# Cross attention with a routed expert layer: the softmax shift on Pool, the split token doubled by a transfer, the bias of v folded into the output bias, and a new order on all engines

## The diff under test

The shift of each sequence (three small operations) is made by Pool in place of VectorE, in a buffer of its own for each of two slots. The token, split into a high and a low half, is written once by ScalarE and VectorE, and a transfer copies it to the place of the second expert's row; Pool's scatters of the second row wait for it. The bias of v is no longer added to v: a small product with Wo at the start adds its effect to the output bias, and the bare copy of v goes to ScalarE. The first load of W1 and those that follow are issued by ScalarE, no longer by Pool. The order of all engines is new: the transposed products of a group's first sequence stand in its own body and the values of its last sequence in the next, the places of the tokens are worked out in the middle of the body, and the eight scatters stand in the second half of Pool's body, with the shift of the fourth sequence between them.

```diff
         kb_col = sb("kb_col", [P, 1])
-        vb_row = sb("vb_row", [P, C])
+        vb_col = sb("vb_col", [P, 1])
+        vb_cols = sb("vb_cols", [P, C])
         ob_row = sb("ob_row", [P, C])
         wr_sb = sb("wr_sb", [P, RD])
...
 
         score_max = sb("score_max", [P, 2, HG, 4])
-        shift = sb("shift", [P, HG, 4])
+        shift = sb("shift", [P, 2, HG, 4])
         shift_part = sb("shift_part", [P, 2, P], F32R)
         shiftT = sb("shiftT", [2 * H, 2, P])
...
-        STAGES = ["ctxT", "attT", "wo", "k", "turn1", "kr0", "kr2", "kr1", "kr3", "xT", "turn2", "q", "v", "qr3", "qr0", "tokT", "qr2", "logits", "turn3", "qr1", "mixT", "turn4", "rank", "bias"]
+        STAGES = ["ctxT", "k", "attT", "turn1", "wo", "kr2", "kr3", "kr1", "kr0", "xT", "v", "q", "tokT", "turn2", "logits", "qr2", "qr3", "qr1", "qr0", "turn3", "rank", "mixT", "bias", "turn4"]
...
             if c < 0:
-                return PRE + turns
+                return PRE + ["bo"] + turns
...
-                     (vb_row[:, :], row(bv)), (ob_row[:, :], row(bo)), (wr_sb[:, 0:2], wr), (wr_sb[:, 2:RD], wg),
+                     (vb_col[:, :], bv.rearrange("(p a) -> p a", a=1)), (ob_row[:, :], row(bo)), (wr_sb[:, 0:2], wr), (wr_sb[:, 2:RD], wg),
...
+            def second_copy(g):
+
+                hold(sp, tok_low, g.n + 1)
+                sp.dma_start(pay[:, g.par, :, 1, 0:C], pay[:, g.par, :, 0, 0:C]).then_inc(token_twice, 16)
+
             def prologue(g, no):
                 load_ctx(g.plus(3), no)
                 k_diagonal(g, 4, no)
                 k_diagonal(g, 5, no)
                 q_diagonal(g, 4, no)
-                q_diagonal(g, 5, no)
+                k_diagonal(g, 6, no)
                 send_shift(g, 4, no)
-                k_diagonal(g, 6, no)
 
             def body(g, no, pre, post):
                 if not pre:
                     load_ffn()
+                q_diagonal(g, 1, no)
                 k_diagonal(g, 3, no)
+                send_shift(g, 1, no)
                 q_diagonal(g, 2, no)
-                send_shift(g, 1, no)
+                k_diagonal(g, 4, no)
+                if post:
+                    second_copy(g.plus(-1))
                 send_shift(g, 2, no)
                 q_diagonal(g, 3, no)
-                k_diagonal(g, 4, no)
                 k_diagonal(g, 5, no)
                 send_shift(g, 3, no)
                 q_diagonal(g, 4, no)
-                q_diagonal(g, 5, no)
+                k_diagonal(g, 6, no)
                 send_shift(g, 4, no)
-                k_diagonal(g, 6, no)
                 if pre:
                     load_ctx(g.plus(3), no)
 
             def tail(g, no):
-                pass
+                second_copy(g.plus(-1))
 
             bodies(sp, prologue, body, tail, (NG - 4) // 2)
...
-            def scatter(g, s):
+            def shifts(g, s):
+
+                q = Seq(g, s)
+                if not q.there:
+                    return
+                top = score_max[:, q.slot, :, :].rearrange("p m j -> p (m j)")
+                hold(pool, max_done, HG * q.b + HG)
+                pool.tensor_scalar(shift_part[:, q.slot, 0:H], top, CLAMP, floor_max, ALU.min, ALU.max)\
+                   .then_inc(shift_steps, 1)
+                pool.tensor_scalar(shift[:, q.slot, :, :].rearrange("p m j -> p (m j)"), top, CLAMP, floor_max,
+                                  ALU.min, ALU.max).then_inc(shift_steps, 1)
+                pool.wait_ge(shift_steps, 3 * q.b + 2)
+                pool.tensor_tensor(shift_part[:, q.slot, H:2 * H], shift[:, q.slot, :, :].rearrange("p m j -> p (m j)"),
+                                  shift_part[:, q.slot, 0:H].bitcast(F32), ALU.subtract).then_inc(shift_steps, 1)
+
+            def scatter(g, s, t):
 
                 hold(pool, route, ROUTE * g.n + ROUTE)
-                for t in range(TOP):
-                    pool.indirect_dma_start(
-                        rows, bass.IndirectOffsetOnAxis(ap=slot_at[:, g.par, s, t:t + 1], axis=0),
-                        pay[:, g.par, s, t, :], None, bounds_check=E * CAP + P - 1, oob_is_err=False)\
-                        .then_inc(scattered[g.par], 16)
+                if t:
+                    hold(pool, token_twice, 16 * g.n + 16)
+                pool.indirect_dma_start(
+                    rows, bass.IndirectOffsetOnAxis(ap=slot_at[:, g.par, s, t:t + 1], axis=0),
+                    pay[:, g.par, s, t, :], None, bounds_check=E * CAP + P - 1, oob_is_err=False)\
+                    .then_inc(scattered[g.par], 16)
...
-            for e in range(2):
-                pool.dma_start(w1_raw[:, e, :], w1_v[:, e, :]).then_inc(w1_loaded[e], 16)
-
-            def load_w1():
-
-                for e in range(2, E + 1):
-                    pool.wait_ge(w1_split, e - 1)
-                    pool.dma_start(w1_raw[:, e % 2, :], w1_v[:, e, :] if e < E else d1).then_inc(w1_loaded[e % 2], 16)
-
...
             def prologue(g, no):
-                pool.wait_ge(small_loaded, 16 * SMALL)
+                pool.wait_ge(stage_copied[no["bo"].bank], no["bo"].at + 1)
                 add_bo(g.plus(1))
-                pass
+                shifts(g, 4)
 
             def body(g, no, pre, post):
+                shifts(g, 1)
                 if pre:
                     rstd(0, g.plus(1))
+                if pre:
                     norm_x(g.plus(1))
                 if post:
                     rstd(1, g.plus(-1))
                 if pre:
                     add_bo(g.plus(1))
-                if post:
-                    scatter(g.plus(-1), 1)
-                    scatter(g.plus(-1), 0)
-                    scatter(g.plus(-1), 3)
-                    scatter(g.plus(-1), 2)
-                if not post:
-                    load_w1()
+                shifts(g, 2)
+                shifts(g, 3)
+                if post:
+                    scatter(g.plus(-1), 2, 1)
+                    scatter(g.plus(-1), 0, 1)
+                if post:
+                    scatter(g.plus(-1), 3, 1)
+                    scatter(g.plus(-1), 1, 0)
+                shifts(g, 4)
+                if post:
+                    scatter(g.plus(-1), 3, 0)
+                    scatter(g.plus(-1), 0, 0)
+                if post:
+                    scatter(g.plus(-1), 1, 1)
+                    scatter(g.plus(-1), 2, 0)
 
             def tail(g, no):
                 pass
                 rstd(1, g.plus(-1))
-                for s in range(G):
-                    scatter(g.plus(-1), s)
+                for t in range(TOP):
+                    for s in range(G):
+                        scatter(g.plus(-1), s, t)
 
             bodies(pool, prologue, body, tail)
...
         def _(act):
+            for e in range(2):
+                act.dma_start(w1_raw[:, e, :], w1_v[:, e, :]).then_inc(w1_loaded[e], 16)
             act.wait_ge(consts, IDENT_AT)
             act.copy(ident16[:, :], ident[:, :]).then_inc(consts_s, 1)
...
                 elif name[:2] == "qr":
                     act.copy(q_rows[:, g.par, int(name[2]), :], ps).then_inc(copied, 1)
+                elif name == "v":
+                    act.copy(v_sb[:, g.par, :, :, 0:D], ps.rearrange("p (s h d) -> p s h d", s=G, d=D))\
+                        .then_inc(copied, 1)
                 elif name == "tokT":
...
                 act.wait_ge(scattered[g.par], SENT * g.half + 16)
                 act.wait_ge(tok_ready, G * g.n + G)
-                act.copy(pay[:, g.par, :, :, 0:C // 2].bitcast(F16), twice(tok[:, :, :])).then_inc(tok_high, 1)
+                act.copy(pay[:, g.par, :, 0, 0:C // 2].bitcast(F16), tok[:, :, :]).then_inc(tok_high, 1)
 
             def router_exp(g):
...
+                if 1 <= e < E:
+                    act.wait_ge(w1_split, e)
+                    act.dma_start(w1_raw[:, (e + 1) % 2, :], w1_v[:, e + 1, :] if e + 1 < E else d1)\
+                       .then_inc(w1_loaded[(e + 1) % 2], 16)
                 act.wait_ge(w1_loaded[e % 2], 16 * (e // 2 + 1))
                 act.mul(w1_part[:, 0, e * FF:(e + 1) * FF], w1_raw[:, e % 2, :], WSCALE).then_inc(w1_high, 1)
...
                                        start=(h == 0), stop=(h == 1))
+                elif name == "bo":
+                    pe.wait_ge(vb_spread, 1)
+                    mm = pe.matmul(ps[:, 0:C], vb_cols[:, :], wo_sb[:, :], start=True, stop=True)
                 elif name == "attT":
                     pe.wait_ge(att_ready, G * g.n + G)
...
+                stage("bo", g.plus(1), no)
                 pe.wait_ge(v_padded, 1)
                 score(g, 4, 0, no)
                 score(g, 4, 1, no)
                 score(g, 4, 2, no)
                 score(g, 4, 3, no)
+                score(g, 5, 0, no)
                 turn(g, 4, no)
+                score(g, 5, 1, no)
+
+            def body(g, no, pre, post):
+                if pre:
+                    stage("ctxT", g.plus(1), no)
+                score(g, 1, 2, no)
+                values(g, -1, 0)
```

(205 more changed lines are left out.)

130 lines of the change are left out of this document (39 added, 91 removed).

## The program it belongs to

```python
def _L0_xattn_ref(query, key_value, Wq, bq, Wk, bk, Wv, bv, Wo, bo):
    q = (query @ Wq + bq).reshape(B, Nq, H, D).transpose(0, 2, 1, 3)
    k = (key_value @ Wk + bk).reshape(B, Nkv, H, D).transpose(0, 2, 1, 3)
    v = (key_value @ Wv + bv).reshape(B, Nkv, H, D).transpose(0, 2, 1, 3)
    attn = jnp.einsum('bhqd,bhkd->bhqk', q, k) * scale
    attn = jnp.clip(attn, -CLAMP, CLAMP)
    attn = jax.nn.softmax(attn, axis=-1)
...
    x = jnp.einsum('bhqk,bhkd->bqhd', attn, v).reshape(B, Nq, Cq)
    return x @ Wo + bo

def _hybrid_moe(x, Wr, br, Wg, bg, W1, b1, W2, b2, D1, d1b, D2, d2b):
    rp = jax.nn.softmax(x @ Wr + br, axis=-1)
    gp = jax.nn.softmax(t @ Wg + bg, axis=-1)
    vals, idx = jax.lax.top_k(gp, TOP_K)
    vals = vals / jnp.sum(vals, axis=-1, keepdims=True)
    cw = jnp.zeros((T, E), t.dtype).at[jnp.arange(T)[:, None], idx].add(vals)
    h = jax.nn.relu(jnp.einsum('td,edf->tef', t, W1) + b1)
    eo = jnp.einsum('tef,efd->ted', h, W2) + b2
    moe = jnp.einsum('te,ted->td', cw, eo).reshape(b, s, d)
    dense = jax.nn.relu(x @ D1 + d1b) @ D2 + d2b
    return rp[..., 0:1] * moe + rp[..., 1:2] * dense

x = x + _L0_xattn_ref(_layernorm(x), ctx_768, ...)
x = x + _L0_ffn_ref(_layernorm(x), ...)
```

## The kernel as it stood

| | us |
|---|---|
| median of 3 runs | 553.75 |
| the three runs | 552.54, 553.75, 556.57 |
| the profiled execution | 557.53 |
| its span in the trace | 555.5 |
| busy in the span: PE / PEld / DVE / ACT / POOL | 451.9 / 347.4 / 336.2 / 301.7 / 196.6 |

### One profiled run, no edit

How to read it: one execution, slowest core, us unless ns; L and a number is a source line. 1 busy time by engine, 2 the same in 40 slices (tenths; PEclk the granted TensorE clock), 3 DMA queues, 4 the chain that set the end, 5 groups by cost and what they waited for, 6 DMA issues and landing times.

```text
span 555.5 us, 15092 instructions
## 1 busy us (share of the span) xinstructions
PE 451.9 (81%) x4312; PEld 347.4 (63%) x4313; DVE 336.2 (61%) x1053; ACT 301.7 (54%) x758; POOL 196.6 (35%) x227
## 2 busy tenths in 40 slices
PE   2277778898879888888886279799999999999994
PEld 1144445555546555555554147698988888889994
DVE  4537778988888888888897174372333333333327
ACT  2225756747457475564662144565655555556662
POOL 7004104063280450823606004251444444454510
PEclk9968989999999999999999568898999999999998
DMA  5333542352333423423238410022222222222158
GB/s 130 133 69 75 134 118 42 74 129 45 75 88 61 113 53 70 110 57 87 59 66 225 57 22 25 16 69 50 55 62 66 60 60 71 69 63 64 44 182 272
DMA packets 78675, 46.15 MB, mean 83 GB/s; under 512 B 18036, under 2 KB 75074, under 8 KB 78642
## 3 DMA queue, kind: packets, MB, share of 16 engines
q1 hardware_dynamic: 73506, 34.84, 27.0%
q0 software_dynamic: 5136, 10.89, 6.1%
HBM read 17.77 MB, written 11.67 MB: 53 GB/s over the span
## 4 chain that ended last, share of the span: by engine, by line
PE 44%; DVE 19%; issue 16%; POOL 10%; SPq 5%; DMA 3%; ACT 2%; POOLq 0%; DVEq 0%; ACTq 0%
PE bank L1185 16%; PE bank L1173 11%; POOL routed_rows L590 6%; DVE score_max L1318 4%; PE bank L1006 3%; PE bank L946 3%; DVE probs L1343 2%; PE bank L916 2%; PE bank L931 2%; POOL ln_rstd L541 2%; PE bank L1218 2%; DVE tok L1269 2%; SPq L435 1%; SPq L419 1%; ACT tokT L719 1%
## 5 line engine op out<-in xcount | busy, mean ns | idle before, releaser
L878 ACT ACTIVATE probs<-bank,b_sb 128x128 f32<-128x128 f32 x416 | 118.9, 369 | 80.0 <-PE bank L1173 77.5
L590 POOL DMA_INDIRECT routed_rows<-pay,slot_at x64 | 66.1, 1034 | 181.3 <-DVE slot_at L1477 164.2
L1185 PE MATMUL bank<-w_sb,probs 128*128 (+1 forms) x832 | 119.7, 288 | 5.4 <-ACT probs L878 5.0
L1318 DVE TENSOR_REDUCE score_max<-bank 128x4 f32<-128x512 f32 x128 | 85.9, 685 | 39.0 <-PE bank L916 38.5
L1185 PEld LDWEIGHTS bank<-w_sb,probs 128*128 128x128 f32 x832 | 102.6, 194 | 9.7 <-issue 6.5
L756 ACT ACTIVATE probs<-bank 128x512 f32<-128x512 f32 x128 | 72.9, 598 | 50.0 <-PE bank L931 49.7
L656 POOL DMA_INDIRECT expert_out<-probs,row_all x72 | 69.9, 970 | 84.8 <-DVE probs L1689 79.3
L931 PE MATMUL bank<-q_diag,k_rows 128*128 128x512 f32 x128 | 58.3, 471 | 23.9 <-issue 19.0
L1173 PE MATMUL bank<-xn,w_part 128*128 128x128 f16 x864 | 64.2, 221 | 6.4 <-issue 5.7
L1173 PEld LDWEIGHTS bank<-xn,w_part 128*128 x864 | 56.8, 98 | 11.1 <-issue 8.1
L916 PE MATMUL bank<-k_diag,q_rows 128*128 128x512 f32 x128 | 56.4, 460 | 3.5 <-DVE score_max L1318 1.6
(11 more groups left out here) (164 smaller groups left out, 647.8 us busy)
## 6 DMA issues: line engine op xcount, KB each, us to landing
k_diag<-k_rows SPq DMA_DIRECT2D x128, 64.0 KB
q_diag<-q_rows SPq DMA_DIRECT2D x96, 64.0 KB
row_all<-routed_rows SPq DMA_DIRECT2D x72, 65.0 KB, 1.8
row_all<-in_L_ffn_W_dram POOLq DMA_DIRECT2D x8, 256.0 KB, 3.2
w_sb<-in_L_ffn_W_dram SPq DMA_DIRECT2D x8, 256.0 KB
k_rows<-expert_out SPq DMA_DIRECT2D x4, 512.0 KB, 5.7
q_rows<-expert_out SPq DMA_DIRECT2D x4, 512.0 KB, 10.2
out_dram<-xs SPq DMA_DIRECT2D x8, 256.0 KB, 3.6
```

Of the source, the lines that this page charges most:

```text
L590: pool.indirect_dma_start(rows, bass.IndirectOffsetOnAxis(ap=slot_at[:, g.par, s, t:t + 1], axis=0), pay[:, g.par, s, t, :], None, bounds_ ...
L878: act.activation(hid[:, parity(k), c, :], hid_bank[parity(k)][:, c * P:(c + 1) * P], ACT.Relu, bias=bias[:, c:c + 1]).then_inc(relu_done, 1)
L1185: mm = pe.matmul(y_bank[parity(k)][:, 0:C], hid[:, parity(k), c, :], w2_e[:, c * C:(c + 1) * C], start=(c == 0), stop=(c == FC - 1))
L1318: dve.tensor_reduce(score_max[:, q.slot, m, :], score_bank[m % 2].rearrange("p (j t) -> p j t", j=4), AX.X, ALU.max).then_inc(max_done, 1)
```

## Forecast, written ahead of the run

It took TensorE as the bound, 30.8 us plus waits, 34.1 us a body: about 12.5 us saved over seven bodies, perhaps 1 in body 0, 2 lost in last body and start; net about -11.5, 542 us, range 529 to 556.

## On the chip

New time over old: 0.9398, so faster.

The changed kernel takes 522.04 us (median of 4 runs, 519.97 to 522.55) where the kernel before takes 555.16 us (median of 4 runs): a ratio of 0.9398, interval 0.9343 to 0.9453, or 33 us less. The profiled execution took 519.97 us with a span of 518.2 us, against a span of 555.5 us before.

What follows compares the result with a forecast made beforehand.

Steps and rivals of the forecast that it cites:

- TensorE is the bound and its work stays: Steady bodies: TensorE's work is unchanged and sets the bound, 30.8 us a body plus waits the strict orders leave.
- VectorE loses some 3 us of work: Each body: v's copy (0.68 us), twelve shift operations (2.0 us) and half the token's write leave VectorE's 30.8 us.
- feared delay of the shift through Pool: Every body: Pool's shift, behind scatters, delays the turn; 2 us more for each of eight, 570 us; slower given 0.15.
- loop through Pool's scatters: Steady body of 35.9 us: late places, eight scatters of 1.05 us, then Pool's next norm; the new order cuts it.
- body of 34.1 us, 1.8 us saved: Steady body: falls from 35.9 us to 34.1 us, 1.8 us saved in each of seven.
- the 12.5: Seven steady bodies: 1.8 us saved in each, about 12.5 us in all.
- one more for the first body: Body 0: gains perhaps 1 us, as Pool no longer loads W1.
- 3.3 us of waits: Steady body of 34.1 us: waits that the strict orders still leave on top of TensorE's 30.8 us.
- put at 2 us more together with the start: Last body and start: less TensorE work before the weights' pause, and early W1 loads competing with first inputs; 2 us lost.
- pause for the feed-forward weights: Last body: TensorE stands 13.2 us while these weights fill the queue ahead of the diagonals; the new order keeps that.

Runs made afterwards that it cites:

- the three other kernels in the old order: The kernel before with scatters behind the next body's norms (0.9851), with the moves of v and the token (1.0037), and with both (0.9837).

## Afterwards

### Why the prediction had the direction right and the size wrong

The main cause of the 33 us is the new order of all engines, and behind it the moves of work that fit this order. With the order alone (the loads of W1 issued by ScalarE as in the changed kernel), and the shift, v and the token all made as before, the kernel took 539.75 us, a ratio of 0.965, which is 18 of the 33 us. This holds with v's copy ahead of the token's low half; with it one place later the order alone took 545.9 us, 10 of the 33. The order takes TensorE's waits for the shift out of the body: 5.3 us in three bodies before, none named in four bodies of the new order even with VectorE making the shift. In one body at full clock it took 32.5 us, where the kernel before had 36.5 and the changed kernel 31.4. But its other bodies ran at a lower clock, and over seven bodies it took 34.5 us each, 10 of the 29 us that the whole change takes out of them; the rest of its gain lies in the last group and the tail.

The three moves of work bring the other 15 us. Undone one at a time in the changed kernel they cost 9.5 us (the token), 3.6 (the shift) and 2.8 (v, ahead of the token), 15.9 in sum; for the last two the intervals overlap that of the changed kernel. The moves of v and the token gained nothing in the old order (559.1 us, ratio 1.004); the shift on Pool was not tried there. How much of the 15 us is the work itself and how much the clock isn't separated, and which part of the new order brings its 18 us isn't either, but for the scatters: moved alone they brought 8.6.

Point by point:

- **That TensorE is the bound and its work stays** held: 30.5 busy us per body before, 30.0 after.
- **That VectorE loses some 3 us of work** held nearly (30.8 to 28.3 us a body), and one part of it counted for little by itself: with the shift back on VectorE, 1.9 us of work a body, the kernel took 525.6 us, 3.6 us more. The feared delay of the shift through Pool didn't come: TensorE waited 0.5 us for it in four bodies, where before it had waited 5.3 us for VectorE's shift in three.
- **That the rest of a body is held by the loop through Pool's scatters** (places known late, eight scatters, only then the norms) was the step that failed: the loop was there, but it was not the only thing that held the rest. With the scatters alone moved behind the norms the kernel took 546.9 us, most of the gain lying in the last group and the tail; in the two bodies that ran at full clock it was worth 1.6 us each (36.5 to 34.8, and 36.1 to 34.5), and as a mean over three bodies, at a clock of 0.97, only 0.3. A second chain stood close behind it. It is the way of the shift: a transposed product ends, SyncE issues four transfers of a later diagonal, 0.6 to 0.8 us each, only then sends the shift, which takes 2.3 us to land, and the next transposed product waits for it; 5.7 us from product to product. That the new order cuts this chain is seen in TensorE's waits, which in the steady bodies no longer name the shift's transfer; the swap on SyncE's queue was not tried by itself.
- **The body of 34.1 us, 1.8 us saved**, was the mis-sized term. It measured 31.8 us over seven bodies, 4.1 us saved: 28.9 us in place of the 12.5 and one more for the first body. The 1.8 us are near what the scatters alone are worth at full clock (1.6), and 34.1 us is near what the order alone takes (34.5). What it left out is the second chain and what the moves of work do inside the new order. The prediction left 3.3 us of waits on top of TensorE's work without naming which waits those would be; 1.9 us stayed.
- **The last group and the tail, put at 2 us more together with the start**, measured 9.3 us less, of which the scatters moved alone bring 7.6. The pause for the feed-forward weights stayed as expected (13.2 us before, 12.3 after). At the start the first product came 2.3 us later (6.57 us against 4.23), but the first transposed product only 0.4. Unforeseen was the tail: before, eight scatters of the group before the last stood on Pool ahead of the last group's norm, and TensorE stood 4.1 us and then ran at a granted clock of 0.57 for the next 4 us. Places worked out mid-body had these scatters done 5.7 us before the norm. The trace of before showed this row; the prediction applied its own argument on the scatters to the bodies alone.

That the time fell is thus no luck, but the forecast had the cause in part only.

What the moves of v and the token are worth inside the new order goes with one wait. The token's transposes wait for the token's low half and for their bank, which v may hold. With the token written twice the wait was 1.33 us in place of 0.37, and the kernel took 531.5 us; with v copied by VectorE behind the token's low half 1.48 us and 533.2 us; with the very same copy one place earlier 0.79 us and 524.8 us. A body with the longer waits can cost more than the wait, as TensorE's granted clock falls behind it in some bodies: with the token written twice two successive bodies had the same wait, and took 32.3 us at a granted clock of 1.00 and 33.8 us at 0.95, where the changed kernel took 31.4 and 31.5. The Trainium skill, page "TensorE: Matmul & The Clock Gate", section "HAM oscillation — how this bites in real kernels", describes a loop whose recurring waits send TensorE back to its lower clock each time, so that the cost is paid in every turn. The traces agree in kind only: in the order alone, with v behind the token, each of five bodies ran at a clock of 0.91 to 0.95, but with the token written twice only three of five did, and the waits here, 1.3 to 2.4 us, are shorter than those of that loop.

### What to carry to other kernels

A chain of waits names one loop; before pricing its removal, ask of the waits that the bottleneck engine shows in the same stretch which chain would end last then, and follow that one through the issuing queues too. What moving work off an engine is worth depends on the order around it: two of the moves brought nothing in the old order and some 12 us in the new one. A copy one place earlier in an in-order engine can be worth most of what taking it away is worth (8.3 of 11.1 us here). Compare bodies at the same granted clock before reading a small difference: 1.6 us a body looked like 0.3. A kernel of equal bodies has a last one and a tail where the same argument holds with other numbers; price them separately.

### What the runs showed of the hardware

Short waits of TensorE, one of 1.3 to 2.4 us in a body of 32 to 36 us, stood ahead of falls of the granted clock from 2.4 to 1.2 GHz, in some bodies and not in others with the same wait of 1.33 or 1.48 us. In the run with the token written twice, windows of 4 us around one such wait read as below. TensorE stood 0.84 us up to 187.16 us and 1.33 us up to 188.99 us:

```profile
184.00:188.00 4.00, 2.82 (x13) 1.63 (x13) 3.07 (x6) 2.49 (x5) 2.23 (x5) 1.00 0.43 83
188.00:192.00 4.00, 3.01 (x26) 1.93 (x27) 3.30 (x5) 2.16 (x4) 0.00 (x0) 0.60 0.08 16
192.00:196.00 4.00, 3.74 (x24) 2.43 (x22) 3.35 (x24) 3.24 (x8) 0.58 (x3) 0.97 0.11 22
```

Where this wait was 0.37 or 0.79 us the clock of the steady bodies stayed at 1.00. The longest wait doesn't decide it, though: the kernel before had waits of up to 1.5 us in three bodies and stayed at 1.00, while the three other kernels in the old order, with none over 1.4 us, ran their bodies at a mean of 0.95 to 0.97. What sets the fall there is not shown.

The small operations of the shift, 128x16, took 0.20 to 0.22 us on Pool (median of 32 each) and 0.17 us on VectorE, and an issue of a diagonal's transfer held SyncE's queue for 0.60 to 0.83 us in the run with the scatters alone moved behind the norms. The shift's transfer took 2.31 us (kernel before) and 2.34 us (scatters behind the norms). The Trainium skill, page "SBUF — State Buffer", section "The DMA setup-cost knee", puts a roughly fixed 2 us on every transfer, and the two traces agree.
